# One small transformer block with routed experts: half-array projections, an alternating scatter, and table reads by pairs

## The edit

- The embedding's and the output projection's bias was added by two matmuls with one row each, a high and a low part. The two parts are now two rows of one matmul.
- The latent projection is written as two 64-column tiles of the array, one for each 128 tokens. Keys and values then come from two 64-row tiles, one for each 128 tokens, in one step `kv` in place of `k` and `v`.
- The routing was done in two steps, `rt1` and `rt2`. It is now done in five, `rtA`, `rtB`, `sl`, `wj` and `tb`, with the expert weights (`wj`) behind the table (`tb`).
- TensorE waits before six steps of small matmuls until a given number of scattered tiles was issued (`SCATTERED`), beside `CLEAR_OF`, which has new numbers.
- The second shared down product writes other banks, so it need not wait for the first to be added.
- Expert numbers and row addresses were read from the table 16 at a time. They are now read two at a time, on TensorE behind the gate and up matmuls of the pair before.
- All four written orders are new.

```diff
-GRP = 16
...
-ROUTE_OPS, SLOT_OPS, TAB_OPS = 20, 8, 9
-PE_ORDER = """h0.0 h0.1 h0.2 h0.3 tr1.0 tr1.1 lat.0 q.0 lat.1 k.0 q.1 v.0 tr1.2 v.1 lat.2 k.1 sc.0 k.2 sc.1 tr1.3 q.2 lat.3 q.3 v.2 pv.0 sc.2
-k.3 v.3 pv.1 wo.0 sc.3 h0.4 wo.1 tr2.0 pv.2 h0.5 tr1.4 lg.0 tr2.1 wo.2 lg.1 lat.4 q.4 k.4 tr1.5 v.4 pv.3 tr2.2 lat.5 rank.1 lg.2 k.5 wo.3
-sc.4 q.5 h0.6 tr2.3 v.5 h0.7 sc.5 lg.3 tr1.6 lat.6 q.6 tr1.7 k.6 v.6 lat.7 k.7 rank.3 pv.4 sc.6 q.7 wo.4 v.7 pv.5 sc.7 wo.5 tr2.4 lg.4
-pv.6 wo.6 tr2.5 pv.7 lg.5 wo.7 tr2.6 lg.6 gu.0 rank.5 gu.1 tr2.7 lg.7 gu.2 sd.0 gu.3 rank.7 gu.4 gu.5 tab.0 sd.1 gu.6 sd.2 gu.7 sd.3"""
...
-DVE_ORDER = """ln1.0 ln1.1 ln1.2 ln1.3 iota.0 smx.0 sum.0 smx.1 T.0 sum.1 brow.0 T.1 ps2.0 smx.2 sum.2 ps2.1 dn2.0 T.2 smx.3 ln1.4 dn2.1 sum.3 ps2.2 T.3
-ln1.5 dn2.2 rt1.1 ps2.3 rt2.1 dn2.3 smx.4 ln1.6 sum.4 ln1.7 T.4 smx.5 rt1.3 sum.5 rt2.3 ps2.4 T.5 smx.6 dn2.4 sum.6 ps2.5 T.6 smx.7 dn2.5
-sum.7 ps2.6 T.7 dn2.6 ps2.7 rt1.5 dn2.7 rt2.5 gm.0 gm.1 rt1.7 gm.2 sa.0 rt2.7 gm.3 gm.4 gm.5 tab.0 sa.1 gm.6 sa.2 gm.7 sa.3"""
-POOL_ORDER = """rs1.0 rs1.1 rs1.2 rs1.3 iota.0 rs2.0 rs1.4 rs2.1 rs1.5 rs2.2 rs2.3 s0.1 rs1.6 rs1.7 s1.1 s2.1 s3.1 rs2.4 s0.3 rs2.5 s1.3 rs2.6 s2.3
-s3.3 rs2.7 s0.5 s1.5 s2.5 s3.5 s0.7 s1.7 s2.7 s3.7"""
-CLEAR_OF = {(0, 0): (5, 4), (0, 1): (6, 4), (0, 2): (6, 4), (0, 3): (7, 5), (1, 0): (8, 6), (1, 1): (8, 7), (1, 2): (8, 8)}
+GROUP_OPS, EXPERT_OPS, SLOT_OPS, WEIGHT_OPS, TAB_OPS = 11, 4, 5, 8, 9
+PE_ORDER = """h0.0 h0.1 h0.2 tr1.0 h0.3 q.0 tr1.1 lat.0 tr1.2 lat.1 kv.0 tr1.3 q.1 sc.0 kv.1 q.2 lat.2 sc.1 lat.3 q.3 kv.2 kv.3 pv.0 sc.2 pv.1 wo.0 sc.3
+wo.1 h0.4 pv.2 h0.5 tr2.0 tr2.1 wo.2 tr1.4 lg.0 lat.4 lg.1 q.4 pv.3 tr2.2 tr1.5 kv.4 rank.1 lat.5 wo.3 q.5 h0.6 kv.5 lg.2 sc.4 h0.7 tr2.3
+tr1.6 lg.3 lat.6 sc.5 q.6 tr1.7 kv.6 lat.7 pv.4 sc.6 rank.3 q.7 kv.7 sc.7 pv.5 wo.4 wo.5 pv.6 tr2.4 wo.6 lg.4 pv.7 tr2.5 lg.5 wo.7 tr2.6
+lg.6 gu.0 rank.5 tr2.7 gu.1 lg.7 gu.2 sd.0 gu.3 rank.7 gu.4 gu.5 tab.7 gu.6 sd.1 gu.7 sd.2 sd.3"""
+ACT_ORDER = """relu.0 relu.1 xn1.0 relu.2 te1.0 xn1.1 relu.3 xn1.2 qe.0 te1.1 late.0 xn1.3 late.1 te1.2 ve.0 ke.0 te1.3 qe.1 sel.0 ve.1 ke.1 exp.0 late.2
...
+DVE_ORDER = """ln1.0 ln1.1 ln1.2 ln1.3 iota.0 smx.0 sum.0 brow.0 smx.1 T.0 sum.1 T.1 ps2.0 smx.2 ps2.1 sum.2 dn2.0 T.2 dn2.1 smx.3 ln1.4 ps2.2 sum.3 ln1.5
+dn2.2 T.3 rtA.1 rtB.1 ps2.3 sl.1 wj.1 dn2.3 ln1.6 smx.4 ln1.7 sum.4 rtA.3 T.4 smx.5 rtB.3 sum.5 sl.3 smx.6 wj.3 sum.6 T.5 ps2.4 T.6 smx.7
+ps2.5 dn2.4 sum.7 dn2.5 ps2.6 T.7 dn2.6 ps2.7 rtA.5 dn2.7 rtB.5 sl.5 gm.0 wj.5 gm.1 rtA.7 gm.2 rtB.7 sa.0 sl.7 gm.3 tb.7 gm.4 wj.7 tc.7 gm.5
+gm.6 sa.1 gm.7 sa.2 sa.3"""
+POOL_ORDER = """rs1.0 rs1.1 rs1.2 rs1.3 iota.0 rs2.0 rs2.1 rs1.4 rs1.5 rs2.2 s0.1 rs2.3 rs1.6 s1.1 rs1.7 s2.1 s3.1 s0.3 s1.3 rs2.4 s2.3 rs2.5 rs2.6 s3.3
+rs2.7 s0.5 s1.5 s2.5 s3.5 s0.7 s1.7 s2.7 s3.7"""
+CLEAR_OF = {(0, 0): (4, 4), (0, 1): (5, 4), (0, 2): (6, 4), (0, 3): (7, 5), (1, 1): (8, 6), (1, 2): (8, 7), (1, 3): (8, 8)}
+SCATTERED = {('sc', 4): 1, ('sc', 5): 2, ('pv', 4): 3, ('sc', 7): 5, ('pv', 6): 6, ('pv', 7): 7}
...
-            def bias_rows(out, high, low):
-
-                for k, r in enumerate((high, low)):
-                    pe.matmul(out, one_r[:, :], r[:, :].unsqueeze(1).to_broadcast([1, HT, D]), start=k == 0, stop=False, skip_group_check=True)
+            def turn(s, c):
+                if (s, c) in SCATTERED:
+                    pe.wait_ge(scattered, SCATTERED[s, c])
+
+            def bias_row(out, parts):
+
+                pe.matmul(out, one_r[:, :], parts[:, :].unsqueeze(1).to_broadcast([2, HT, D]), start=True, stop=False, skip_group_check=True)
...
-                        last = pe.matmul(b0[:, 0:HC], aw[:, W_L + k * P:W_L + k * P + P], xnt[i][:, k, :], start=k == 0, stop=k == 1)
+                        for t in range(HT):
+                            rows = slice(t * 64, t * 64 + 64)
+                            last = pe.matmul(b0[rows, 0:P], aw[:, W_L + k * P + t * 64:W_L + k * P + t * 64 + 64], xnt[i][:, k, tile_cols(t)],
+                                             start=k == 0, stop=k == 1, tile_position=(0, t * 64), skip_group_check=True)
...
-                if s == "k":
-                    pe.wait_ge(lat_done, n)
-                    for m in range(KD):
-                        last = pe.matmul(b0[:, m * HC:(m + 1) * HC], aw[0:64, W_K + m * P:W_K + m * P + P], lat[i][0:64, :], start=True, stop=True)
-                    last.then_inc(k_mm, 1)
-                if s == "v":
+                if s == "kv":
+
                     pe.wait_ge(lat_done, n)
                     pe.wait_ge(q_done, n)
-                    for t in range(HT):
-                        last = pe.matmul(token_major(b1)[:, t, :], lat[i][0:64, tile_cols(t)], aw[0:64, W_V:W_V + D], start=True, stop=True)
-                    last.then_inc(v_mm, 1)
+                    for m in range(KD):
+                        for t, b in enumerate((b0, b1)):
+                            rows = slice(t * 64, t * 64 + 64)
+                            pe.matmul(b[:, m * P:m * P + P], aw[rows, W_K + m * P:W_K + m * P + P], lat[i][rows, :], start=True, stop=True,
+                                      tile_position=(t * 64, 0))
+                    for t, b in enumerate((b0, b1)):
+                        rows = slice(t * 64, t * 64 + 64)
+                        last = pe.matmul(b[:, D:2 * D], lat[i][rows, :], aw[rows, W_V:W_V + D], start=True, stop=True, tile_position=(t * 64, 0))
+                    last.then_inc(kv_mm, 1)
                 if s == "sc":
 
+                    turn(s, c)
...
-                if j:
-                    pe.wait_ge(sh_added, j)
+                if j == 0:
+                    pe.wait_ge(h1_done, NHC)
+                elif j == 1:
+                    pe.wait_ge(slot_done, NCH)
+                    pe.wait_ge(tab_done, 2)
                 else:
-                    pe.wait_ge(h1_done, NHC)
+                    pe.wait_ge(sh_added, j - 1)
                 for t in range(NT):
                     for u in range(NSH):
-                        last = pe.matmul(token_major(bank(1 + t // 2 * 2, 0))[:, t % 2, :], h_s[:, j % 2, u, tile_cols(t)], ffn[:, u, 2 * D:3 * D],
+                        last = pe.matmul(token_major(bank(1 + t // 2 * 2, j % 2))[:, t % 2, :], h_s[:, j % 2, u, tile_cols(t)], ffn[:, u, 2 * D:3 * D],
...
             held = {}
+            held[0] = [columns(e) for e in load_tab(pe.engine, 0, 0, 2, NE - 1)]
             for p in range(PAIRS):
-                if p % (GRP // 2) == 0:
-                    experts = load_tab(pe.engine, 0, 2 * p, 2 * p + GRP, NE - 1)
-                held[p] = [columns(experts[2 * p % GRP + j]) for j in range(2)]
                 gate_up(p, held[p])
+                if p + 1 < PAIRS:
+                    held[p + 1] = [columns(e) for e in load_tab(pe.engine, 0, 2 * p + 2, 2 * p + 4, NE - 1)]
...
-                if s == "rt1":
-                    routing(c // 2)
-                if s == "rt2":
+                if s == "rtA":
+                    groups_of(c // 2)
+                if s == "rtB":
+                    experts_of(c // 2)
+                if s == "sl":
                     slots_of(c // 2, b1)
-                if s == "tab":
+                if s == "wj":
+                    weights_of(c // 2)
+                if s == "tb":
+                    table(b1)
+                if s == "tc":
                     dve.wait_ge(tab_tr, 1)
...
-                if c == NCH - 1:
-                    table(b)
...
+            def weights_of(c):
...
-                if p % (GRP // 2) == 0:
-                    experts = load_tab(dve.engine, 0, 2 * p, 2 * p + GRP, NE - 1)
+                experts = load_tab(dve.engine, 0, 2 * p, 2 * p + 2, NE - 1)
...
+                pool.sem_inc(scattered, 1)
```

More of the change, by code:

```diff
@@ L64 @@
[L64 to L67, removed]
@@ new lines @@
+qe.2 sel.1 p32.0 late.3 qe.3 exp.1 ke.2 ve.2 p32.1 ve.3 ps.0 sel.2 ke.3 ps.1 exp.2 p32.2 sel.3 xn2.0 relu.4 ps.2 xn2.1 relu.5 exp.3 te2.0
+te2.1 xn1.4 p32.3 te1.4 lge.0 xn1.5 late.4 lge.1 xn2.2 qe.4 ps.3 te2.2 te1.5 ve.4 ke.4 late.5 qe.5 relu.6 ke.5 lge.2 xn2.3 ve.5 sel.4 xn1.6
+relu.7 te2.3 te1.6 exp.4 lge.3 late.6 xn1.7 p32.4 sel.5 qe.6 te1.7 ve.6 ke.6 exp.5 ps.4 late.7 sel.6 p32.5 qe.7 exp.6 ve.7 ke.7 p32.6 sel.7
+ps.5 exp.7 xn2.4 ps.6 p32.7 te2.4 lge.4 xn2.5 ps.7 te2.5 xn2.6 lge.5 te2.6 lge.6 xn2.7 si.0 te2.7 si.1 lge.7 si.2 si.3 si.4 si.5 si.6 si.7"""
@@ L124, in tower @@
         row = sb("row", [P, 2 * D + NE])
[L125 to L130, removed]
+        row_h = sb("row_h", [2, D], F32R)
+        row_2 = sb("row_2", [2, D], F32R)
+        one_r = sb("one_r", [2, P], F32R)
+        second = sb("second", [2, 1])
+        brow = sb("brow", [2, D])
+        brow_h = sb("brow_h", [2, D], F32R)
+        brow_2 = sb("brow_2", [2, D], F32R)
         tri_s = sb("tri_s", [P, NGRP * NGRP])
@@ L160, in tower @@
             sd.append(sb(f"sd{i}", [P, NB, SEQ], over=f"xn{i}"))
-            lat.append(sb(f"lat{i}", [P, HC], over=f"xn{i}"))
```

(96 more changed lines are left out.)

3 lines of the change are left out of this document (removed).

## What the kernel has to compute

```python
def reference(x, ...):                       # x: 128 x 256 x 8; 2048 tokens of 256
    h = relu(patches(x) @ conv_w @ emb_w + emb_b)
    n = layernorm(h)
    q, latent = n @ Wq + bq, n @ Wl + bl     # 256 -> 256 and 256 -> 64
    k, v = latent @ Wk + bk, latent @ Wv + bv
    h = h + softmax(q k / 4) v @ Wo + bo     # 16 heads of 16, sequences of 16 tokens
    y = layernorm(h)
    s = sigmoid(y @ router.T)                # 16 experts in 4 groups
    # the best 2 groups by their two best experts, then the best 4 experts of those
    w = 2.5 * s[chosen] / sum(s[chosen])
    routed = sum_over_chosen(w * (silu(y @ gate_e.T) * (y @ up_e.T)) @ down_e.T)
    shared = (silu(y @ sg.T) * (y @ su.T)) @ sd.T
    return h + routed + shared
```

## Baseline

| what | value |
|---|---|
| time, median of 3 runs | 428.36 us (424.03 to 430.71) |
| the profiled execution: its time, its span | 426.65 us, 424.8 us |
| embedding, attention, routing, scatter | 0 to 244 us |
| loop over 40 pairs, until its last result is scattered | 244 to 390 us |
| read back and sum | 390 to 425 us |
| TensorE matmul busy, whole span | 352.5 us (83%) |
| VectorE, ScalarE, GpSimd busy | 182.8, 172.4, 160.4 us |
| TensorE's granted clock, 40 to 80 us, 230 to 375 us | 0.60, 0.98 of full |
| GpSimd busy with the scatter before the loop | 108 to 230 us, 63.5 us of it |

### One profiled run, no edit

One profiled execution on the slowest core, in us unless ns is written; L12 is line 12 of the kernel. 1 busy time (PEld: TensorE's weight loads), 2 busy tenths in 40 slices (PEclk: granted clock), 3 DMA queues, 4 the chain that ended last, 5 costly groups with the idle time before them and its releaser, 6 DMA issues.

```text
span 424.8 us, 9595 instructions
## 1 busy us (share of the span) xinstructions
PE 352.5 (83%) x3492; PEld 267.4 (63%) x3492; DVE 182.8 (43%) x619; ACT 172.4 (41%) x334; POOL 160.4 (38%) x205
## 2 busy tenths in 40 slices
PE   4997689999996888898089489999999998992575
PEld 2565467687775566554046368788788787881564
DVE  1412714886687564774522213222222232320791
ACT  2385435576575424340001025444455454431433
POOL 0310000320572345757374005556566465564000
PEclk9998655998888866799669979999999999996698
DMA  7297000000111111212125544545445455301994
GB/s 227 58 372 302 2 2 3 3 2 2 56 69 41 56 56 54 107 67 111 59 107 184 159 132 141 167 128 159 152 138 181 137 157 165 117 30 33 395 405 157
DMA packets 30015, 51.94 MB, mean 122 GB/s; under 512 B 5515, under 2 KB 21136, under 8 KB 29969
## 3 DMA queue, kind: packets, MB, share of 16 engines
q1 hardware_dynamic: 23056, 34.00, 24.3%
q0 software_dynamic: 6912, 17.32, 11.2%
HBM read 29.53 MB, written 23.86 MB: 126 GB/s over the span
## 4 chain that ended last, share of the span: by engine, by line
PE 68%; issue 9%; DVE 7%; DMA 6%; SPq 5%; ACT 2%; another core or an unknown queue 2%; POOL 0%; POOLq 0%; DVEq 0%
PE banks L545 17%; PE banks L562 8%; PE banks L461 6%; PE banks L406 5%; PE banks L536 4%; DMA yl<-yr 4%; PE banks L370 4%; PE banks L448 4%; PE banks L432 3%; PE banks L380 3%; PE banks L412 2%; PE banks L418 2%; PE banks L394 2%; SPq L340 2%; PE banks L554 2%
## 5 line engine op out<-in xcount | busy, mean ns | idle before, releaser
L1019 POOL DMA_INDIRECT yr<-ys,yidx x80 | 77.8, 972 | 82.0 <-issue 42.0
L545 PE MATMUL banks<-ffn,xts 128*128 x320 | 77.6, 386 | 4.6 <-issue 4.6
L999 POOL DMA_INDIRECT xs<-xn,idx x64 | 63.5, 993 | 41.9 <-issue 23.4
L545 PEld LDWEIGHTS banks<-ffn,xts 128*128 128x128 f32 x320 | 58.6, 193 | 12.5 <-issue 5.9
L951 DVE TENSOR_TENSOR hb<-g_s,banks 128x256 f32<-128x256 f32 x40 | 16.8, 421 | 78.0 <-ACT g_s L696 64.8
L515 PE MATMUL banks<-xn2t,ffn 128*128 128x512 f32 x64 | 31.9, 644 | 14.0 <-DVE h_s L781 13.6
L562 PE MATMUL banks<-ffn,hts 128*128 x160 | 41.3, 380 | 0.6 <-DVE hts L956 0.6
L976 POOL TENSOR_TENSOR rstd<-mv,rstd 128x2 f32<-128x2 f32 x16 | 3.1, 196 | 102.0 <-DVE mv L726 102.0
L696 ACT ACTIVATE g_s<-banks 128x256 f32<-128x256 f32 x40 | 15.3, 383 | 62.1 <-issue 43.0
L515 PEld LDWEIGHTS banks<-xn2t,ffn 128*128 128x128 f32 x64 | 12.8, 206 | 28.2 <-DVE h_s L781 14.4
L675 ACT ACTIVATE xts<-banks 128x512 f32<-128x512 f32 x40 | 23.9, 597 | 15.1 <-PE banks L536 13.1
(11 more groups left out here) (160 smaller groups left out, 569.9 us busy)
## 6 DMA issues: line engine op xcount, KB each, us to landing
xb<-xs SPq DMA_DIRECT2D x80, 136.0 KB
yl<-yr SPq DMA_DIRECT2D x16, 512.0 KB, 9.7
ffn<-ffn_w SPq DMA_DIRECT2D x18, 384.0 KB, 7.8
xs<-zero SPq DMA_DIRECT2D x17, 136.0 KB, 6.4
out_t<-out_s SPq DMA_DIRECT2D x8, 256.0 KB, 6.0
yr<-ys,yidx POOLq DMA_INDIRECT x80
x_s<-x_t SPq DMA_DIRECT2D x8, 128.0 KB, 3.0
xs<-xn,idx POOLq DMA_INDIRECT x64
```

The source lines that it names most:

```text
L545: last = pe.matmul(banks[:, 1 + p % 2, j * D:(j + 1) * D].rearrange("p (a i) -> p a i", a=2), xts[:, p % XT, j, k, :], w[j][0][:, k, :, :] ...
L999: pool.indirect_dma_start(xs, bass.IndirectOffsetOnAxis(ap=idx[:, c * NT + t, j:j + 1], axis=0), xn2[2 * c + t // HT][:, t % HT, :], None, ...
L1019: pool.indirect_dma_start(yr, bass.IndirectOffsetOnAxis(ap=yidx[:, p % YB, j:j + 1], axis=0), ys[:, p % YB, j, :], None, bounds_check=TOK ...
```

## Timing with the edit

Run time went down by 5.4%.

The changed kernel takes 404.1 us (median of 10 runs, 400.66 to 412.67) against 427.89 us for the kernel before (median of 10 runs, 423.12 to 433.45). The ratio is 0.946, 95% interval 0.9411 to 0.9508. The forecast was 407 us with a range of 394 to 421 us.

A forecast was written before the change was run, and what follows sets the result against it. TensorE's list bounds the kernel to about 185 us, then VectorE's routing and GpSimd's scatter, and from 244 us the loop's matmuls. Sum: 428.4 - 14 - 5 - 2 = 407 us, range 394 to 421 us.

The forecast's parts named there:

- Projections and biases: Before the router logits: half-array tiles side by side and two-row bias save 24 us of busy time, 14 us on the path.
- the missing 10 us: Busy time saved but not on the path, since TensorE also waits for ScalarE, VectorE and scattered tiles.
- The stretch up to the loop: Before the loop: the shared product goes ahead of the table, so VectorE's product and table run at once, 5 us.
- GpSimd's 16 last DMAs: Before the loop: indirect DMAs, to 229.5 us, become the limit behind the table, so no more than 5 us is won.
- The table reads: In the loop: forty short, mostly hidden reads replace five costing some 6 us; 4 us given back, 2 us won.
- The waits by turns: Up to about 185 us: six new waits for scattered tiles put some idle time back where GpSimd is late.
- The way to the other side: In the loop: 39 open reads of 1.33 us, +52 us less 6 us, about 455 us; chance of slower 0.10.

## Looking back

### Why the prediction was right

The main cause is less work on TensorE ahead of the router logits, with shorter table reads, placed behind a burst of matmuls, second. Putting only the whole-width projections and the doubled bias matmuls back moved the last logits from 176.0 to 189.1 us at nearly the same granted clock. The kernel then took 422.3 us, with three of its four runs at a clock near 0.85; at equal clocks it is 10 to 12 us longer than the changed kernel. Putting them back together with the reads of 16 numbers and the old place of one product gave 429.65 us, where the changed kernel took 402.4 us and the kernel before 432.26 us on the same chip.

- **Projections and biases.** The prediction counted 24 us of busy time less and 14 us of it on the path, as TensorE would wait more for other engines and for scattered tiles. In the changed kernel keys and values took 11.6 us instead of 21.5 us and the latent 5.3 us instead of 10.0 us: half, as predicted for tiles that run side by side. By the Trainium skill, page "TensorE: Matmul & The Clock Gate", section "Part 3: Packing small matmuls — row/col tiling", matmuls at distinct tile positions of the array run concurrently; the trace agrees, at half the time with two tiles. The bias matmuls went from 18.8 us (5.4, 5.1, 4.2 and 4.1 us) to 11.4 us, 7.4 us less. That is 22.0 us in all, near the 24 us. Of it 9.6 us show in the first profile, whose granted clock up to the logits was 0.78 against 0.81. The changed kernel without TensorE's waits had 0.81 as well, and its logits came at 171.3 us, 14.3 us earlier than before; the one with only the reads of 16 put back had 0.82, and they came at 170.8 us. With the work put back, at 0.77, they came 13.1 us later than at 0.78. So 13 to 14 us is the size at a nearly equal clock, as predicted. The reason that the prediction gave for the missing 10 us is not what the traces show. TensorE's idle time up to the logits is 25.5 us before, and 26.4 and 27.3 us in the two kernels just named, only 1 to 2 us more. The changed groups took 27.5 us in both instead of 50.3 us, 22.8 us less, but TensorE's whole busy time fell by only 15.2 and 16.6 us (160.1 to 144.9 and 143.5 us). Other groups took 6 to 8 us more, for instance the router logits 10.6 and 10.0 us instead of 8.3 us, and 16 shared matmuls 9.0 us in both instead of 7.3 us. Why they did was not tested. So the 14 us are right in size, and in part by luck.
- **The stretch up to the loop.** The prediction counted 5 us for running a shared product beside the table. Behind the logits the table was transposed 4.4 us sooner (30.0 us instead of 34.4 us). But in four other profiles with the new order 29.5 to 29.9 us then passed until the first gate and up matmul, against 27.2 us before, so 2 us is what is usually left, and 4.1 us in the first profile. With the product put back behind the table, beside the other three parts, the whole way from the logits to the loop took 62.5 us instead of 59.6 us. The reason read from the traces: SyncE issues the 16 DMAs that clear the rows past each expert's count as soon as the table is there, and the loop's first load waits for them. In the chain of the kernel before (start, length, what), they were issued at 0.7 us and more each while GpSimd scattered, until 229.5 us, and shortly behind it, and then every 0.5 us:

```profile
226.13 1.40 SPq L340
...
231.06 0.70 SPq L340
...
232.31 0.33 SPq L340
...
232.83 0.33 SPq L340
...
233.34 0.33 SPq L340
```

  In the chain of the changed kernel the last of them lands, and the loop's first table read follows:

```profile
219.22 0.69 SPq L343
...
225.58 1.91 DMA xs<-zero
...
227.63 0.49 SPq L309
```

  Earlier clears meet more of the scatter. Their issue took 14.8 us before (222.4 to 237.2 us) and 14.5 us with four parts put back, beside 7.1 and 6.5 us of scatter, and 16.7 to 17.9 us in the six profiles with the product ahead of the table, beside 12.3 to 12.6 us of it. So the limit behind the 5 us is not GpSimd's 16 last DMAs, as the prediction had it, but these clears, which were the limit before the change too: in the changed kernel the scatter ended at 221.3 us and the last clear landed at 227.5 us.
- **The table reads.** This is the step that was mis-sized most. The prediction gave the five reads 6 us and took 4 us of it back for 40 short reads that would not all be hidden, so that 2 us were left. The loop became 5.4 to 5.5 us shorter in three profiles (137.8 to 132.3 and 132.4 us), and 6.6 us in the first, where the clock was higher at the loop's start. That is twice what the prediction left for it, and more, since what it took back for unhidden reads was not lost. A read of two numbers took TensorE's sequencer 0.54 us and one of sixteen 1.33 us; placed behind the eight gate and up matmuls, 1.73 us of work, the short one left no gap at all. With reads of 16 put back in their old place the loop took 137.7 us and 4.1 us of idle time "issue" returned. Whether a read of 16 would be hidden behind the same matmuls was not tested. By the Trainium skill, page "DMA: Bandwidth & Descriptors", section "Latency and other measured facts", a `tensor_load` has a floor of about 600 ns; the trace differs, since 40 reads of two numbers took SyncE 474 ns each.
- **The waits by turns.** The prediction let them put some idle time back. With TensorE's six waits taken out the kernel took 406.4 us, ratio 0.942 against 0.946: no difference. So the idle time that they were to put back is nothing that can be measured.
- **Not predicted.** The last stage, read back and sum, took 41.5 to 42.1 us in the five profiles with reads by pairs, against 39.8 us before and 40.3 and 40.6 us with reads of 16 put back. Its granted clock is 0.74 to 0.75 in the five and 0.75 to 0.78 in the three. That takes back about a quarter of what the reads gave. The cause was not tested.
- **The way to the other side.** The prediction named it as reads of two that cost as much as reads of sixteen, in the open. One of two took 0.4 of the time of one of sixteen, and all were hidden.

So the total, 407 us against a measured 404.1 us, came out right with one term too small (the reads) and one too large (the stretch up to the loop), which cancel: 14.3 us at equal clock, 2 us, 5.4 us and -1.7 us are 20.0 us, where the prediction summed 21 us. The profiles at an equal clock up to the logits, of the kernel before and of the changed kernel without TensorE's waits, differ by 20.0 us in their spans. The medians differ by 23.8 us; the rest is within the spread of the runs, 12 us from the lowest to the highest of the changed kernel.

### What to carry to other kernels

Price a saving on the engine that sets the stage, and at an equal granted clock: here 22 us less in the groups that were changed gave 13 to 14 us, while one profile alone would have said 9.6 us. Compare the engine's whole busy and idle time too, as other groups can take more. When a table of numbers steers a loop, read the next numbers right behind the longest burst of queued work rather than many at once ahead of it: here a read of 0.54 us behind 1.73 us of matmuls cost no idle time. And when a stage ahead of a fixed resource is made earlier, look at what it will then overlap; here the clears ran into GpSimd's scatter and half the gain was given back.

### What the runs showed of the hardware

GpSimd's indirect DMAs seem to hold up the other engines, TensorE's stream among them. For the last chunk, VectorE's slot step waits for TensorE's rank matmuls, whose records end at 196.7 us in the kernel before and at 187.0 us in the changed one. It starts 9.4 and 10.5 us later. Timelines, VectorE and GpSimd, of the kernel before:

```profile
206.12 0.23 DVE L865 TENSOR_TENSOR slot<-banks,er 128x64 f32<-128x64 f32 x1 [8.72 <-remote]
```

```profile
201.37 0.97 POOL L999 DMA_INDIRECT xs<-xn,idx  x1 [0.31 <-issue]
202.64 0.97 POOL L999 DMA_INDIRECT xs<-xn,idx  x1 [0.30 <-issue]
209.28 0.97 POOL L999 DMA_INDIRECT xs<-xn,idx  x1 [5.66 <-DVE xn L877]
```

The same of the changed kernel:

```profile
197.57 0.23 DVE L890 TENSOR_TENSOR slot<-banks,er 128x64 f32<-128x64 f32 x1 [8.76 <-remote]
```

```profile
192.69 0.97 POOL L1046 DMA_INDIRECT xs<-xn,idx  x1 [0.30 <-issue]
193.97 0.97 POOL L1046 DMA_INDIRECT xs<-xn,idx  x1 [0.30 <-issue]
200.73 1.27 POOL L1046 DMA_INDIRECT xs<-xn,idx  x1 [5.79 <-DVE xn L902]
```

The slot step starts 3.5 and 3.6 us after the last of the chunk before's sixteen DMAs was issued, and in the six other profiles of this study 3.7 to 3.8 us after it. From one chunk's slot step to the last one's it is 25.9 to 26.2 us in all eight, while the last logits came anywhere between 170.8 and 194.8 us. Between the kernel before and the changed one the rank matmuls came 1.1 us sooner behind the earlier slot step (16.5 and 15.5 us), and the last slot step did not. So behind the second last chunk it seems to be the 16 DMAs, one every 1.28 us, and not the last chunk's logits and ranks, that set when the last chunk goes on. Counted by the earlier slot step, the work saved ahead of it moved it from 180.2 to 171.6 us in the first profile, and to 166.9 us at the clock of the kernel before. The profile calls the releaser "remote", and no run here shows what it is; that TensorE's instructions are held back by the scatter's traffic would fit, but it was only argued.
